# A hand-written prologue for a pipelined attention and expert tower: three fronts ahead of the first scores, six restacking transfers in place of ten

**Profiler page.** How to read it: one execution, slowest core, us unless ns; L and a number is a source line. 1 busy time by engine, 2 the same in 40 slices (tenths; PEclk the granted TensorE clock), 3 DMA queues, 4 the chain that set the end, 5 groups by cost and what they waited for, 6 DMA issues and landing times.

```text
span 335.9 us, 5461 instructions
## 1 busy us (share of the span) xinstructions
PE 280.2 (83%) x2000; PEld 200.0 (60%) x2000; DVE 244.5 (73%) x595; ACT 118.4 (35%) x245; POOL 84.7 (25%) x96
## 2 busy tenths in 40 slices
PE   0457281877698899999999899989999999999894
PEld 0345170555465577766776677667766766667673
DVE  8353254678769887988798879887988885657763
ACT  3012131246354544434443444344434453441000
POOL 5235248472201310222032303220210121120211
PEclk9995755589979999999999999999999999999999
DMA  3619699009809608800790079008900000000000
GB/s 112 254 45 129 71 104 104 0 11 119 83 3 125 68 0 101 92 4 31 99 93 5 31 101 93 2 31 101 94 28 8 0 4 33 2 1 33 0 31 31
DMA packets 16197, 19.13 MB, mean 57 GB/s; under 512 B 2524, under 2 KB 13607, under 8 KB 16044
## 3 DMA queue, kind: packets, MB, share of 16 engines
q1 hardware_dynamic: 15404, 18.25, 38.6%
q0 software_dynamic: 768, 0.55, 1.3%
HBM read 5.30 MB, written 2.10 MB: 22 GB/s over the span
## 4 chain that ended last, share of the span: by engine, by line
PE 41%; DVE 23%; issue 11%; POOL 9%; DMA 7%; SPq 4%; ACT 3%; POOLq 0%; DVEq 0%; ACTq 0%
PE e_bank L419 13%; PE f_bank L419 7%; PE o_bank L536 6%; DVE acc L885 5%; DVE neg_max L806 4%; POOL qk L345 3%; PE t_pair L501 3%; DMA stacks<-parts 3%; DMA stacks<-max_rows 3%; SPq L284 3%; PE s_pair L419 2%; POOL h L332 2%; PE m_bank L548 2%; PE m_bank L419 2%; POOL res L363 1%
## 5 line engine op out<-in xcount | busy, mean ns | idle before, releaser
L687 ACT ACTIVATE probs<-t_pair 128x512 f32<-128x512 f32 x128 | 69.7, 597 | 91.4 <-PE t_pair L501 90.9
L806 DVE TENSOR_REDUCE neg_max<-s_pair 128x2 f32<-128x512 f32 x120 | 76.7, 681 | 14.0 <-PE s_pair L473 14.0
L419 PE MATMUL e_bank<-ew_h,y_h 128*128 128x512 f32 x92 | 40.4, 439 | 4.6 <-DVE acc L881 2.7
L501 PE MATMUL t_pair<-stacks 50*128 50x256 f32 x192 | 35.1, 310 | 3.9 <-DMA stacks<-max_rows 1.9
L885 DVE SCALAR_TENSOR_TENSOR acc<-e_bank,mask,acc 128x256 f32<-128x256 f32 x66 | 28.8, 477 | 11.3 <-PE e_bank L419 10.9
L501 PEld LDWEIGHTS t_pair<-stacks 50*128 50x128 f32 x192 | 24.4, 186 | 20.7 <-issue 17.1
L419 PE MATMUL e_bank<-ew_h,y_l 128*128 128x512 f32 x92 | 36.3, 395 | 0.0
L419 PE MATMUL e_bank<-ew_l,y_h 128*128 128x512 f32 x92 | 36.3, 395 | 0.0
L536 PE MATMUL o_bank<-probs,vals 128*32 128x256 f32 x512 | 35.1, 393 | 1.3 <-ACT max_rows L662 1.3
L473 PE MATMUL s_pair<-stacks 48*128 48x256 f32 x176 | 35.1, 325 | 0.4 <-DVE neg_max L806 0.4
L345 POOL TENSOR_TENSOR qk<-rope_a,rope_b 128x512 f32<-128x512 f32 x16 | 20.7, 1292 | 54.8 <-DVE rope_b L793 54.8
(11 more groups left out here) (123 smaller groups left out, 557.0 us busy)
## 6 DMA issues: line engine op xcount, KB each, us to landing
stacks<-parts SPq DMA_DIRECT2D x48, 128.0 KB
stacks<-parts SPq DMA_DIRECT2D x12, 256.0 KB
ew_raw<-in_expert_w SPq DMA_DIRECT2D x1, 2048.0 KB, 7.9
late_stacks<-parts SPq DMA_DIRECT2D x16, 128.0 KB
out<-res SPq DMA_DIRECT2D x8, 256.0 KB, 2.1
late_stacks<-parts SPq DMA_DIRECT2D x4, 256.0 KB
probs<-in_w_qkv SPq DMA_DIRECT2D x2, 384.0 KB, 3.4
stacks<-max_rows SPq DMA_DIRECT2D x24, 8.0 KB
```

The costliest lines, as they stand in the source:

```text
L419: m = mm(o, a(c), w(c), start=(n == 0), stop=(n == 3 * C - 1))
L501: m = mm(t_pair[:, half, c * N:(c + 1) * N], stacks[b % STACKS][r:r + KM, pair, 1, c * P:(c + 1) * P], stacks[b % STACKS][r:r + KM, pair, ...
L687: nc.scalar.activation(probs[:, (2 * v + half) % RING, :, :].rearrange("p c n -> p (c n)"), t_pair[:, half, :], ACT.Exp, scale=SCALE).then ...
L806: v.tensor_reduce(neg_max[:, k // 4, :, 4 * half + k % 4], score_pair(b, k)[:, half, :].rearrange("p (t n) -> p t n", t=NT), AX.X, ALU.max ...
```

**Starting point.**

- median of 3 runs: 340.52 us
- the profiled execution: time, span: 337.72 us, 335.9 us
- TensorE matmul busy: 280.2 us (83%)
- VectorE busy: 244.5 us (73%)
- ScalarE busy: 118.4 us (35%)
- GpSimd busy: 84.7 us (25%)
- granted TensorE clock, mean: 0.933
- share of the chain that ended last: PE 41%, DVE 23%, issue 11%, POOL 9%, DMA 7%

**Reference program.**

```python
h = embeddings[x]                                   # written as a one-hot einsum
qkv = layernorm(h) @ w_qkv                          # split into q, k, v
q = q * cos + rotate_half(q) * sin                  # the same for k
attn = softmax(einsum('bhqd,bhkd->bhqk', q, k) * hd ** -0.5)
h = h + (attn @ v) @ w_proj
y = layernorm(h)
chosen = argmax(y @ gate_w.T)                       # one expert for each token
h = h + (y + y @ expert_w[chosen].T)
```

**Modification.** The fronts of batches 0, 1 and 2 are written out in order ahead of the steps (the steps now start at -1), with banks that are idle there (`x_bank`, `turned_bank`, `v_bank`). The split of q and k of batches 1 and 2 stays in steps -1 and 0. `parts` gets two more slabs with a second copy of the high parts, made by ScalarE (`qk_high_again`), so that a restack is six transfers with rows of both operands side by side; a stack's partitions interleave the three products (stride 3). The raw expert weights now lie where `ew_l` is, and are split in step 1 and not in step -1. The expert weights no longer hold up the third stack. TensorE transposes the identity (`warm`) at four places of the prologue. S of batch 0 uses one pair of banks and not two.

```diff
-        parts = sb("parts", [P, 2, 4, N], F32R)
+        parts = sb("parts", [P, 2, 6, N], F32R)
+        HIGHS, LOWS, HIGHS_AGAIN = slice(0, 2), slice(2, 6, 3), slice(4, 2, -1)
...
-        SECOND = dict(stats=-13, norm=-13, x=-12, x_low=-11, qk0=-10, qk1=-9, rotate0=-9, rotate1=-8, t0=-6, low0=-5, t1=-5,
-                      low1=-4, v=-3)
+        ONE = dict(t0=0, low0=0, t1=1, low1=1)
+        TWO = dict(t0=0, low0=1, t1=1, low1=2)
...
-            for b in range(-3, NB + 2):
+            for b in range(-1, NB + 2):
                 step(b, b % 2)
...
             def restack(b):
-                wait(sp, qkl_ok, b * NT + NT)
+                wait(sp, qkh_ok, b * NT + NT)
                 wait(sp, t_ps, (b - STACKS) * NH + NH)
-                for half in range(2):
-                    ...
+                for i in range(3):
+                    if i == 1:
+                        wait(sp, again_ok, b * NT + NT)
+                        wait(sp, qkl_ok, b * NT + NT)
+                    for half in range(2):
+                        r = 64 * half
+                        sp.dma_start(stacks[b % STACKS][r + i:r + KS:3, :, :, :].bitcast(F32).rearrange("d j k n -> d j (k n)"),
+                                     parts[:, half, 2 * i:2 * i + 2, :].bitcast(F32)).then_inc(stack_in, 16)
...
             # GpSimd, ahead of the steps
+            for j in range(3):
+                gather_tile(j)
+            f_rs_of(0)
+            gather_tile(3)
+            f_rs_of(1)
+            rotated_sum(0, 0)
+            rotated_sum(0, 1)
+            gather(2)
+            f_rs_of(2)
+            rotated_sum(1, 0)
+            rotated_sum(1, 1)
+            gate_weights()
+            rotated_sum(2, 0)
+            rotated_sum(2, 1)
+            gather(3)
             steps(step)
...
             # TensorE, ahead of the steps
+            def warm(n):
+                for i in range(n):
+                    tr(s_pair[:, i % 2, 0:P], ident[:, :], ident[:, :])
...
             pe.wait_ge(ident_ok, 1)
+            warm(28)
+            x_transpose(0)
+            warm(6)
+            project_qk(0, 0)
+            project_qk(0, 1)
+            project_v(0)
+            x_transpose(1)
+            warm(4)
+            qk_transpose(0, 0)
+            warm(4)
+            qk_transpose(0, 1)
+            project_qk(1, 0)
+            project_qk(1, 1)
+            project_v(1)
+            x_transpose(2)
+            qk_transpose(1, 0)
+            qk_transpose(1, 1)
+            project_qk(2, 0)
+            project_qk(2, 1)
+            project_v(2)
+            warm(24)
...
             # ScalarE
+            def qk_high_again(b, t):
+                wait(act, qkh_ok, b * NT + t + 1)
+                copy(parts[:, :, HIGHS_AGAIN, t * P:(t + 1) * P], parts[:, :, HIGHS, t * P:(t + 1) * P].bitcast(F32)).then_inc(again_ok, 1)
...
-                    if second(b) and s % 2:
+                    if b == 1 and s % 2:
                         expert_weights(s // 2)
...
             # ScalarE, ahead of the steps
+            x_high(0)
+            values(0)
+            qk_high(0, 0)
+            x_high(1)
+            qk_high(0, 1)
+            qk_high_again(0, 0)
+            qk_high_again(0, 1)
...
+            values(1)
+            x_high(2)
+            values(2)
             steps(step)
...
             # VectorE, ahead of the steps
+            f_norm_a(0)
+            qkv_weights_low()
+            f_norm_b(0)
...
+            x_low(0)
+            f_norm_a(1)
+            f_norm_b(1)
+            rotate(0, 0)
+            rotate(0, 1)
+            qk_low(0, 0)
+            x_low(1)
+            qk_low(0, 1)
...
+            proj_weights_low()
+            f_norm_a(2)
+            f_norm_b(2)
+            rotate(1, 0)
+            rotate(1, 1)
+            x_low(2)
+            rotate(2, 0)
+            rotate(2, 1)
             steps(step)
```

More of the change, by code:

```diff
@@ L69, in tower @@
         ew_h = sb("ew_h", [P, C, N_EXP * D], F32R)
+        with nc.sbuf_tensor("ew_raw", [P, C, N_EXP * D], F32) as ew_raw:
+            pass
         ew_l = sb("ew_l", [P, C, N_EXP * D], F32R)
@@ L86, in tower @@
         qk = sb("qk", [P, NT, 4, HD, 8])
-        parts = sb("parts", [P, 2, 4, N], F32R)
[L88 to L92, removed]
+        parts = sb("parts", [P, 2, 6, N], F32R)
+        HIGHS, LOWS, HIGHS_AGAIN = slice(0, 2), slice(2, 6, 3), slice(4, 2, -1)
+        stacks = [sb(f"stacks{i}", [P, 8, 2, N], F32R) for i in range(STACKS)]
         vals = [sb(f"vals{i}", [P, NT, NH, STRIP]) for i in range(VALS)]
@@ L146, in tower @@
         xt_ps, xh_ok, xl_ok, v_ps, v_ok, qk_ps = map(sem, "xt_ps xh_ok xl_ok v_ps v_ok qk_ps".split())
-        roped, rotated, qkt_ps, qkh_ok, qkl_ok, ones_ok = map(
-            sem, "roped rotated qkt_ps qkh_ok qkl_ok ones_ok".split())
+        roped, rotated, qkt_ps, qkh_ok, qkl_ok, again_ok, ones_ok = map(
+            sem, "roped rotated qkt_ps qkh_ok qkl_ok again_ok ones_ok".split())
         ones_in = sem("ones_in")
@@ L182, in front @@
         def front(k, what):
-            table = SECOND if k == 1 else EARLY if early(k) else FRONT
-            return SLOTS * (k - 2) + table[what]
+            table = {1: ONE, 2: TWO, 3: EARLY}.get(k, FRONT)
+            return SLOTS * (k - 2) + table[what] if k and what in table else None
         def post(k, what):
@@ L202, in front_bank, with x_bank, turned_bank, v_bank @@
             return e_bank if early(k) and t == 1 else f_bank
[L204 to L212, removed]
+        def x_bank(k):
+            return m_bank if k in (1, 2) else f_bank
+        def turned_bank(k, t):
+            return t_bank[t] if k == 1 else front_bank(k, t)
+        def v_bank(k):
+            return o_bank if k < 3 else f_bank
         def maxima_slot(b):
@@ L293, in step @@
                     maximum(b, 1)
-                if b == 0:
-                    sp.wait_ge(ew_l_ok, 8)
-                    ones_rows(2)
                 if here(b, 2):
@@ L309, in ones_rows @@
                     sp.dma_start(stacks[i][r:r + 2, :, 1, :].bitcast(F32), ones[:, :]).then_inc(ones_in, 16)
-            for i in range(2):
+            for i in range(STACKS):
                 ones_rows(i)
+            restack(0)
             steps(step)
@@ L326, in _, with gather_tile @@
             pool.wait_ge(ids_in, 16)
+            def gather_tile(j):
+                b = j // NT
+                pool.wait_ge(h_zero, b + 1)
+                g.indirect_dma_start(h0[:, j, :], None, emb, bass.IndirectOffsetOnAxis(ap=ids[:, j:j + 1], axis=0),
+                                     bounds_check=V - 1, oob_is_err=False).then_inc(gathered[b], 16)
             def gather(b):
[L330 to L333, removed]
+                for t in range(NT):
+                    gather_tile(b * NT + t)
             def f_rs_of(b):
@@ L390, in step @@
                         finish(b - 3)
-                    if s == 6 and b == -2:
-                        gather(2)
-                        gather(3)
                     if s == 6 and b in (-1, 0):
@@ L396, in step @@
                         gather(2 * b + 7)
-                    if s == 6 and b == -1:
-                        gate_weights()
-                    if s % 2 and b == -1:
+                    if s % 2 and b == 1:
                         expert_weights([s // 2])
@@ L402, in step @@
                     finish(b - 2)
-            gather(0)
-            gather(1)
+            for j in range(3):
[13 more added lines that the diff above has]
+            gather(3)
             steps(step)
@@ L423, in x_transpose @@
             def x_transpose(b):
-                wait(pe, v_ok, b)
+                if b == 2:
+                    wait(pe, xl_ok, b)
+                elif b >= 3:
+                    wait(pe, v_ok, b)
+                    wait(pe, qkl_ok, b * NT)
                 wait(pe, f_normed, b * NT + NT)
@@ L428, in x_transpose @@
                         k = (c * NT + t) * P
-                        m = tr(f_bank[:, k:k + P], xn[:, t, c * P:(c + 1) * P], ident[:, :])
+                        m = tr(x_bank(b)[:, k:k + P], xn[:, t, c * P:(c + 1) * P], ident[:, :])
                 m.then_inc(xt_ps, 1)
             def project_v(b):
-                wait(pe, qkl_ok, b * NT + NT)
+                if b >= 3:
+                    wait(pe, qkl_ok, b * NT + NT)
+                else:
+                    wait(pe, v_ok, b)
                 for t in range(NT):
-                    m = product(f_bank[:, t * D:(t + 1) * D], lambda c: x_h[:, c, t, :], lambda c: x_l[:, c, t, :],
+                    m = product(v_bank(b)[:, t * D:(t + 1) * D], lambda c: x_h[:, c, t, :], lambda c: x_l[:, c, t, :],
                                 lambda c: wqkv_h[:, c, 2 * D:3 * D], lambda c: wqkv_l[:, c, 2 * D:3 * D])
@@ L443, in project_qk @@
                     wait(pe, xl_ok, b + 1)
+                    if b == 1:
+                        wait(pe, qkl_ok, 1)
+                    elif b == 2:
```

(69 more changed lines are left out.)

**Outcome.** New time over old: 0.9692, so faster.

The changed kernel takes 328.53 us (median of 4 runs, 327.35 to 330.96), the kernel before beside it 339.34 us (337.9 to 340.59): a ratio of 0.9692, with a 95% interval of 0.9616 to 0.9768. The spans of the two profiled executions are 335.9 and 327.1 us, 8.8 us apart; the medians are 10.8 us apart, and the interval allows 7.9 to 13.0 us.

The account below looks back on a forecast made before the run. TensorE bounds the kernel from about 110 us, so an earlier first T counts: 12 us there, 1 to 2 us more in step 0, 1 to 2 us charged for weights and copies. From 340.5 us that gives 328.5 us, range 321 to 336.

Parts of the forecast that it names:

- an earlier first matmul of T: End of the prologue: the first T matmul, at 68.03 us before, was to start near 56 us, 12 us earlier.
- an earlier start of S: Prologue, batch 0: S was to start at about 42 us instead of 45.34 us, 3.3 us of the 12 us.
- a shorter stretch between S and T: Prologue, batch 0: the 22.7 us from S to T were to shrink, for 8.7 us of the 12 us.
- S with its splits would take 13 us: Prologue, batch 0: with batch 2's front out of its middle, S with two low parts and the split takes some 13 us.
- A step doesn't get shorter: Steady steps: 33.0 us holding 31.73 us of matmul, which the change was not to shorten.
- S at 42 us: Prologue: S of batch 0 at about 42 us, after batch 1 and 2 rotations and a gather sharing DMA with the restack.
- The restack near 38 us: Prologue: the restack of batch 0 was to land near 38 us instead of 40.4 us, through four fewer issues of 0.63 us.
- the maximum rows of batch 0 land behind the restack of batch 1: Ahead of the first T: the maximum rows come behind batch 1's restack, so T starts near 56 us.
- The small terms: Steps 0 and 1 and ScalarE's copies: 1 to 2 us gained by fewer issues, 1 to 2 us charged for weights and copies.

**Why the prediction was right in its time and missed in steps of its sum.**

The prediction was 328.5 us, 12 us less than before, all through an earlier first matmul of T, the transposed scores of batch 0; 328.53 us was measured (ratio 0.9692, interval 0.9616 to 0.9768). Of the 12 us, 3.3 us were to come from an earlier start of S (the scores whose row maxima are taken first) and 8.7 us from a shorter stretch between S and T. Measured were 0.2 and 8.0 us.

**The main cause is the order.** In the old prologue the front of batch 2 (its norm, projections and rotation) stood in TensorE's list between the visits of S of batch 0, and TensorE stood 6.9 us there for rows that VectorE and GpSimd had not normed yet. From the start of S to the first T it took 22.7 us; with that front ahead of S it takes 14.7 us, and T starts at 59.85 us instead of 68.03 us. With the new order alone, the old ten transfers and no transposes of the identity, the kernel takes 0.9784 (0.973 to 0.9839) of the time before; with the six transfers alone in the old order, 0.9968 (0.9938 to 0.9998). With the split of the expert weights moved back beside S the first T still came at 59.8 us, so in the new order their place does not matter for T. The 14.7 us need the six transfers too: with the order alone S started 5.1 us earlier, but 20.7 us passed up to T, as the maximum rows landed only 9.4 us after their issue, and 5.9 us after it with six transfers. This step of the prediction held: that 16 maxima, 10.2 us of work, took 22.7 us because of that front, and that S with its splits would take 13 us without it (from 45.16 us to the end of the last split at 58.3 us in the trace, 13.2 us).

**A step doesn't get shorter: right.** A steady step has 31.74 us of matmul in 33 us, as before, and the lead of 8.8 us in step 2 is still 8.8 us in step 7.

**S at 42 us: missed.** S started at 45.16 us, 0.2 us before its old time, and so the first T came at 59.85 us and not near 56 us. The prediction had named the gather of batch 2 beside the restack (the transfers that copy the split q and k into a stack), but gave it too low a price, and none to the clock that fell while TensorE waited for it, nor to the transposes of the identity, filler for TensorE, ahead of S. The gather landed 5.97 us after its issue, where the first gathers, with no restack beside them, took 2.16 us on the chain. TensorE ran dry from 27.6 to 31.6 us, and the granted clock went from 1.00 to 0.50, which is 1.2 instead of 2.4 GHz, just for the front of batch 2: its first six matmuls took 2.56 us. Then 24 transposes of the identity stood 2.78 us in front of S. With only the two gathers issued earlier on GpSimd, S started at 39.1 us and T at 53.6 us, and the kernel took 325.24 us (0.9611 of the time before). The new restack has a part in the delay: with the old ten transfers in the new order the gather landed 4.34 us after its issue, and S started at 43.1 us. The Trainium skill, "DMA: Bandwidth & Descriptors", section "Issuing engines are not separate DMA queues", says that transfers issued by GpSimd and by SyncE run on the same 16 DMA engines and interleave; the gather's 5.97 us beside the restack, against 2.16 us without it, agrees.

**The restack near 38 us: missed, and without effect on S.** The prediction took off only four issues of 0.63 us. The transfers themselves became faster, 190 instead of 137 GB/s between 25 and 30 us, and the DMA engines were idle by 35 us, but S waited for its front and not for the stack. The faster transfers do count one batch later: the maximum rows of batch 0 land behind the restack of batch 1, as the prediction had it (TensorE waits 2.7 us for them). With the old ten transfers in the new order the first T came at 62.2 us, the kernel took 332.68 us (0.9811), and the span was 3.6 us longer.

**The small terms.** For step 0 a gain of 1 to 2 us was put in, from fewer issues; 1.0 us came, but not shown to come from the issues: from the first T to the copy of the maximum rows in step 1 took 30.1 us before and 29.1 us after, and 29.5 us with the old ten transfers and no transposes of the identity. For step 1 with the expert weights and for the second copies a loss of 1 to 2 us was put in, and 0.4 us came, all of it in step 1. It is not the weights': with their split moved back beside S that step took the same 27.42 us, against 26.99 us before. What takes it stays open.

**The time came out by luck.** By the traces the sum is 8.2 + 1.0 - 0.4 = 8.8 us, not 12 us: the term that carries it, the start of T, was 3.9 us too hopeful. The medians differ by 10.8 us, and the runs of the kernel before spread from 337.9 to 340.59 us. The prediction counted from 340.5 us, the median of three of them; with the fourth it is 339.34 us, and in 20 more runs beside the experiments the medians were 338.24 and 338.55 us. So a gain that was too large was taken from a starting time that was 1 to 2 us too high, and the two nearly cancel.

**The transposes of the identity carry none of it that could be measured.** Without them the kernel took 329.41 us (0.9715, 0.9662 to 0.9769). The last 24 cost 2.78 us directly ahead of S; without any of them T started 1.8 us earlier, but the granted clock then was 0.50 from 45 to 70 us (1.00 from 45 to 50 and from 65 to 70 us with them), and the span was 1.6 us longer.

What stays open: whether the transfers are faster because all rows are 2 KB, where eight of the ten had rows of 1 KB, or because their rows lie 3 partitions apart instead of side by side. No run separates the two. The Trainium skill, "SBUF — State Buffer", section "Door 1: The DMA port swizzle", says that the bandwidth of a transfer depends on how many ports its partitions reach; sixteen neighbouring partitions reach four of them by its table, sixteen partitions 3 apart eight. The measured 190 against 131 GB/s fits that, but fits the longer rows as well. One thing leans towards the partitions: two of the ten transfers have rows of 2 KB as well, and yet the restack of batch 1 in the kernel before moves at most 125 GB/s in any microsecond from 46 to 58 us.

Open too is how the order divides. No run moves the front of batch 2 alone, or takes the expert weights and the gathers out of GpSimd's list in the old order, where they stood ahead of the norm that TensorE waited for (GpSimd came to it at 57.18 us). The change to one pair of banks for S of batch 0 was not run by itself either; T before the change waited for the last maximum, which now ends at 57.9 us, ahead of T's start.

**What to carry to other kernels.**

When a pipeline is filled by the slot table of its steady state, look in its first steps for work that stands inside a stage which doesn't need it: an engine that waits at one entry of its list holds up the entries behind it, and with one early front in the middle of S the stretch to T was 8 us longer here. After such a reordering, ask of each engine's list what the moved work waits for first; here it was a gather issued just as a large transfer began, and issuing it some 5 us earlier brought 6 us more at the first T, of which 4 us were left at the end. Filler work that is to keep a clock up is not free when it stands directly ahead of work that is ready (2.78 us here). And where the runs of the kernel before spread by 2.7 us, a predicted time can come true by its starting value; hold each term against the trace.

**What the runs showed of the hardware.**

28 transposes of the identity, from 1.63 to 7.2 us, hardly made the first projection faster: after 4.4 us of idling its matmuls of 512 columns still started 0.43 us apart, here in the timeline of the kernel after,

```profile
14.78 0.63 PE L428 MATMUL f_bank<-wqkv_h,x_l 128*128 128x512 f32 x1
15.21 0.63 PE L428 MATMUL f_bank<-wqkv_l,x_h 128*128 128x512 f32 x1
```

and 0.23 us apart from 16.8 us on; without any transposes of the identity it was from 17.3 us on. In the kernel before they also start 0.43 us apart from 14.78 to 16.91 us, and yet the window of that stretch has a granted clock of 1.00 (the third number from the end):

```profile
10.00:17.00 7.00, 3.87 (x11) 2.95 (x12) 1.48 (x4) 0.60 (x1) 0.64 (x1) 1.00 0.83 311
```

In the changed kernel the same matmuls start 0.43 us apart from 36.7 to 39.7 us, where the granted clock is 0.50. So in these runs the distance of the matmuls told the clock better than that column before its first fall.

A restack of 1.5 MB between partitions fills the DMA engines at rates that hang on its shape: 131 GB/s with ten transfers, 190 GB/s with six, both read in the same 5 us at a DMA share of 1.00 and 1.03, with the gather of batch 2 in both.

A gather issued as such a restack begins lands late: 5.97 us after its issue beside the six transfers and 4.34 us beside the ten, against 2.16 us for one of the first gathers, with no restack beside it. The first of the six transfers was issued 0.1 us behind that gather and the first of the ten 1.0 us behind it, so the rate and the start are not separated.
